# Encoder in a language-model tower: layer loop written out, a wait ahead of a weight split, max subtraction by 32-row quarters

## Chip, cores and metric

One core of a Trainium2 chip (trn2). The metric is device time in microseconds for one execution of the whole program; lower is better.

## What is computed

The program is an encoder of six layers, then a banded attention with 16 heads, then a routed feed-forward with 16 experts. The change touches the encoder alone. Cut to it, the reference is:

```
L, D, DF, T, EPS = 6, 256, 1024, 512, 1e-05        # x: 8 sequences of 512 ids
h = embed[x] + pos_encoding(T, D)
for l in range(L):
    scores = einsum('btd,bsd->bts', h, h) / sqrt(D)
    probs = softmax(scores, axis=-1)
    mha = einsum('bts,bsd->btd', probs, h)
    h1 = layernorm(h + mha, ln1_g[l], ln1_b[l])
    ff = maximum(h1 @ W1[l] + b1[l], 0.0) @ W2[l] + b2[l]
    h = layernorm(h1 + ff, ln2_g[l], ln2_b[l])
h = h + attention(layernorm(h))
h = h + moe_ffn(layernorm(h))
```

## The kernel before

**Numbers in halves.** Every matmul operand is kept as a high half and a low half in fp32r, and a product is three matmuls (low x high, high x low, high x high: `passes`, L34 to L36).

**Steps.** The encoder works through 6 layers x 8 sequences, one sequence a step. A step (`step` on each engine) runs three things beside each other: the feed-forward of the sequence before (`up`, `down` on PE), the attention mix and first norm of its own sequence (`mix`, `residual1`, `norm1`), and the scores and exponentials of the next (`prep`: `turn_h`, `score`, `turn_scores`, `turn_max`, `less_max`). `u` counts the steps and `t` is four times as large. Each engine has its own instruction stream and the streams meet at semaphores. `schedule` writes the order: `start`, step 0, and then a layer loop `Fori` with an inner loop of three passes over two steps each, two more steps, the second with `layer_end=True`, and `split`. The sixth layer is a written-out copy behind the loop.

**The maximum.** The scores of 512 x 512 lie in four PSUM banks `ps_s`. VectorE takes the row maxima negated (`neg_max`, L512), 128 x 4 numbers, and halves them into `nm` (`halves`): L521 copies the high part to columns 0 to 3, L523 subtracts for the low part in columns 4 to 7; the other columns are zero. PE transposes `nm` (`turn_max`, L743), so that the row of PSUM partition t holds the maxima of tile t. VectorE multiplies it by the mask `own` (`row_of_max`, L532), which lets partition t and partition 4 + t through for tile t. PE adds the result to every row of the scores with a matmul by ones (`less_max`, L748), four times, 128 rows and 512 columns each:

```
pe.matmul(ps_s[c][:, :], ones[:, :], nm_row[:, :, :].rearrange("p i t -> p (i t)"), start=False,
          stop=True, skip_group_check=True).then_inc(less_ps, 1)
```

ScalarE then takes the exponentials and their high halves (L415, L418), VectorE the low halves (`exp_low`, L537). PE's order at the end of a step is score(3), down(0), turn_max, down(1), the four less_max, down(2), down(3), and the next step's up(0) and mix(0).

**Weights.** W1 and W2 of the next layer are in SBUF long before they are used. At the end of a layer ScalarE makes the high halves (L451, L455), and GpSimd the low ones: `split_w1` (L324) in two halves of 128 x 1024 and `split_w2` (L330) of 128 x 2048. GpSimd's order in such a step is: eight `hid_low` with four `rstd1` between them, `v_low`, `add_bias2` (h1b, L310), split_w1 half 0, two `rstd2` (L339), split_w1 half 1, two rstd2, split_w2. The second norm on VectorE (`residual2`, ending in L607, and `norm2`, ending in L619) waits for the rstd2.

Of the kernel before, what the change touches and what calls it, by code (L numbers as in the profile page):

```python
# [12 lines left out]
F32 = mybir.dt.float32  # L13
# [3 lines left out]
ALU = mybir.AluOpType  # L17
ACT = mybir.ActivationFunctionType
AX_X = mybir.AxisListType.X

P = 128
LAYERS, D, DF, V = 6, 256, 1024, 8000
BATCH, T = 8, 512
TT = T // P
# [45 lines left out]
def encoder(nc, ins, both, state, hidden, sorted_x):  # L70
# [5 lines left out]
    with ctx:  # L76
        def sb(name, shape, dt=F32):
            return ctx.enter_context(nc.sbuf_tensor(name, shape, dt))

        def sem(name):  # L80
            return ctx.enter_context(nc.semaphore(name))

        ident, x_tok, y_tok = both.ident, both.x, both.y
# [8 lines left out]
        e_hi, e_lo = sb("exp_hi", [P, TT, T], F32R), sb("exp_lo", [P, TT, T], F32R)  # L92

        nm = sb("nm", [P, P], F32R)
        own = sb("own", [P, TT, P])

        upper = [sb("upper0", [P, 3, P]), sb("upper1", [P, 2, P])]
        nm_row = sb("nm_row", [P, TT, P], F32R)
        ones = sb("ones", [P, P], F32R)
# [12 lines left out]
        negmax, rinv = sb("negmax", [P, TT]), sb("rinv", [P, TT])  # L112
# [4 lines left out]
        ps_s = [ctx.enter_context(nc.psum_tensor(f"ps_s{i}", [P, T], F32)) for i in range(TT)]  # L117
# [18 lines left out]
        fixed_ready, own_ready = sem("fixed_ready"), sem("own_ready")  # L136
# [5 lines left out]
        nm_hi_ready, nm_ready, nm_ps, nm_row_ready = sem("nm_hi_ready"), sem("nm_ready"), sem("nm_ps"), sem("nm_row_ready")  # L142
# [16 lines left out]
        def schedule(eng, start, step, split):  # L159


            start()
            step(0, 0, 0, 1, 0, 0, 1, ffn=False)

            def six_steps(l):
                with eng.Fori(0, 3) as p:
                    step(8 * l + 2 * p + 1, 32 * l + 8 * p + 4, 1, 2 * p + 2, l, l, 4 * l + p + 2)
                    step(8 * l + 2 * p + 2, 32 * l + 8 * p + 8, 0, 2 * p + 3, l, l, 4 * l + p + 2)

            with eng.Fori(0, LAYERS - 1) as l:  # L170
                six_steps(l)
                step(8 * l + 7, 32 * l + 28, 1, 0, l, l, 4 * l + 5)
                step(8 * l + 8, 32 * l + 32, 0, 1, l + 1, l, 4 * l + 5, layer_end=True)
                split(8 * l + 8, 32 * l + 32, l + 1)
            l = LAYERS - 1
            six_steps(l)
            step(8 * l + 7, 32 * l + 28, 1, 0, l, l, None, prep=False)
            step(8 * l + 8, 32 * l + 32, 0, 1, l, l, None, attn=False, prep=False)
# [110 lines left out]
        def _(pool):  # L289
# [8 lines left out]
            def v_low(u, t, par, n):  # L298

                wait(pool, mha_ps, t + 4)  # L300
                pool.wait_ge(v_hi_ready, u + 2)
                pool.tensor_tensor(v_lo[:, :, 0:D], hraw[1 - par][:, :, :], v_hi[:, :, 0:D].bitcast(F32),
                                   ALU.subtract).then_inc(v_lo_ready, 1)

            def add_bias2(u, t, par, lf):

                pool.wait_ge(h1_ready, t)
                pool.wait_ge(ln2_in, (lf + 1) * 48)
                pool.wait_ge(x2_ready, X2 + t - 4)
                pool.tensor_tensor(h1b[:, :, :], h1[1 - par][:, :, :], b2[:, :].unsqueeze(1).broadcast_to([P, TT, D]),  # L310
                                   ALU.add).then_inc(h1b_ready, 1)

            def hid_low(t, f):
                pool.wait_ge(hid_hi_ready, 2 * t - 8 + f + 1)
                if f == 0:
                    wait(pool, ff_ps, t - 4)
                pool.tensor_tensor(hid_lo[:, f, :], hid[f % 2][:, :], hid_hi[:, f, :].bitcast(F32),  # L317
                                   ALU.subtract).then_inc(hid_lo_ready, 1)

            def split_w1(l, half):  # L320

                pool.wait_ge(w1_hi_ready, 2 * l + half + 1)
                sl = slice(half * DF // 2, (half + 1) * DF // 2)
                pool.tensor_tensor(w1_lo[:, :, sl], w1_raw[:, :, sl], w1_hi[:, :, sl].bitcast(F32),  # L324
                                   ALU.subtract).then_inc(w1_lo_ready, 1)
# [7 lines left out]
            def rstd1(t, i):  # L333
                pool.wait_ge(ve1_ready, t + i + 1)
                pool.tensor_tensor(rs1[:, i:i + 1], ve1[:, i:i + 1], minus_half[:, :], ALU.pow).then_inc(rs1_ready, 1)  # L335
# [5 lines left out]
            def first_step():  # L341

                rstd1(0, 0)
                gather(6, (1, 2))
                rstd1(0, 1)
                gather(6, (3,))
                gather(7, (0,))
                rstd1(0, 2)
                gather(7, (1, 2))
                rstd1(0, 3)  # L350
                split_w1(0, 0)
                v_low(0, 0, 0, 1)
                split_w1(0, 1)
                gather(7, (3,))
                split_w2(0)

            def step(u, t, par, b, la, lf, n, attn=True, ffn=True, prep=True, layer_end=False):
                if not ffn:
                    first_step()
                    return  # L360
                for f in range(KF):
                    hid_low(t, f)

                    if f in (0, 2, 4, 6):
                        rstd1(t, f // 2)
                if prep:
                    v_low(u, t, par, n)
                add_bias2(u, t, par, lf)
                if layer_end:
                    split_w1(lf + 1, 0)  # L370
                rstd2(t, 0)
                rstd2(t, 1)
                if layer_end:
                    split_w1(lf + 1, 1)
                rstd2(t, 2)
                rstd2(t, 3)
# [127 lines left out]
        def _(dve):  # L504
# [10 lines left out]
            def halves(u, t):  # L515

                dve.wait_ge(negmax_ready, t + 8)
                wait(dve, nm_ps, u + 1)
                if isinstance(u, int) and u == -1:
                    dve.wait_ge(fixed_ready, 5)  # L520
                dve.tensor_copy(nm[:, 0:TT], negmax[:, :]).then_inc(nm_hi_ready, 1)  # L521
                dve.wait_ge(nm_hi_ready, u + 2)
                dve.tensor_tensor(nm[:, TT:2 * TT], negmax[:, :], nm[:, 0:TT].bitcast(F32),  # L523
                                  ALU.subtract).then_inc(nm_ready, 1)

            def row_of_max(u, t):

                dve.wait_ge(nm_ps, u + 2)
                wait(dve, less_ps, t + 4)
                if isinstance(u, int) and u == -1:  # L530
                    dve.wait_ge(own_ready, 1)
                dve.tensor_tensor(nm_row[:, :, :], ps_nm.unsqueeze(1).broadcast_to([P, TT, P]), own[:, :, :],  # L532
                                  ALU.mult).then_inc(nm_row_ready, 1)

# [95 lines left out]
            def start():  # L630

                dve.wait_ge(ids_in, 16)
                dve.tensor_scalar(neg[:, :], ids[:, :], 0, V, ALU.is_lt, ALU.mult).then_inc(rows_step, 1)
                dve.wait_ge(rows_step, 1)
                dve.tensor_tensor(ids[:, :], ids[:, :], neg[:, :], ALU.add).then_inc(rows_step, 1)
                dve.wait_ge(rows_step, 2)
                dve.tensor_scalar(rows[:, :], ids[:, :], 0, V - 1, ALU.max, ALU.min).then_inc(rows_ready, 1)
                dve.wait_ge(consts_in, 32)
                dve.tensor_tensor(own[:, :, :], ident[:, 0:TT].unsqueeze(2).broadcast_to([P, TT, P]),
                                  ident[:, TT:2 * TT].unsqueeze(2).broadcast_to([P, TT, P]),  # L640
                                  ALU.add).then_inc(own_ready, 1)
                dve.memset(ve2[:, :], EPS).then_inc(x2_ready, X2)
                add_positions(0)
                for j in range(2):
                    hT_low(-1, j)
                add_positions(1)
                neg_max(-1, -4, 0)
                add_positions(2)
                for i in range(1, TT):
                    neg_max(-1, -4, i)  # L650
                halves(-1, -4)
                row_of_max(-1, -4)
                add_positions(3)
                for c in range(TT):
                    exp_low(-4, c)
                add_positions(4)
# [57 lines left out]
        def _(pe):  # L714
# [30 lines left out]
            def less_max(u, t, c):  # L745
                if c == 0:
                    pe.wait_ge(nm_row_ready, u + 2)
                pe.matmul(ps_s[c][:, :], ones[:, :], nm_row[:, :, :].rearrange("p i t -> p (i t)"), start=False,  # L748
                          stop=True, skip_group_check=True).then_inc(less_ps, 1)

            def mix(u, t, i):
# [1387 lines left out]
```

## Time and profile before

| | us |
|---|---|
| median of 3 runs | 2778.17 |
| lowest, highest | 2776.72, 2781.05 |
| the profiled execution | 2776.54 |
| its span, first to last instruction | 2774.6 |

| engine | busy us | share |
|---|---|---|
| PE (matmul) | 2464.5 | 89% |
| PEld (weight load) | 2261.3 | 82% |
| VectorE (DVE) | 2132.9 | 77% |
| GpSimd (POOL) | 1492.7 | 54% |
| ScalarE (ACT) | 1375.2 | 50% |

The encoder is the first two thirds of the span. A matmul's duration in a row covers the time until its result has left the array, so consecutive ones overlap; what one costs PE is the distance from its start to the next start. A row that ends in brackets tells how long the engine stood idle before it and who ended that. L12 is line 12 of the kernel. PEclk is the granted share of TensorE's clock.

### The profile page before, as it was taken

The numbers are of one execution on the slowest core, as the hardware profiler recorded it, in microseconds if no ns is written. First come the engines' busy times: TensorE is split into PE (matmuls) and PEld (weight loads), VectorE is DVE, ScalarE is ACT, GpSimd is POOL, SyncE is SP. The second block draws the span as 40 slices with busy tenths as digits, with TensorE's granted clock in tenths as the row PEclk, the third lists the DMA queues.
The fourth block names the chain that finished last, engine by engine and source line by source line (L and its number), as shares of the span: only waits on it lengthen the run. The fifth ranks groups of instructions, "written<-read, shape, count | busy, mean of one in ns | idle before, by whom it ended". The sixth has DMA issues, their size and how long they took to land. (4 is left out here: it accounts for less than half of the span.)

```text
span 2774.6 us, 62721 instructions
## 1 busy us (share of the span) xinstructions
PE 2464.5 (89%) x21988; PEld 2261.3 (82%) x21988; DVE 2132.9 (77%) x5307; ACT 1375.2 (50%) x2649; POOL 1492.7 (54%) x1401
## 2 busy tenths in 40 slices
PE   4999999999999999999999999858777686389997
PEld 3899989998999899988998899857666675289896
DVE  5777787778777877788777877647888888556878
ACT  2555545555555555554555555437554444155542
POOL 7555565556555655565556655544223266271545
PEclk8999999999999999999999999979999888599999
DMA  5110011101110101002100002022001022496854
GB/s 126 67 46 30 12 53 46 45 19 53 46 45 19 46 31 45 31 21 67 45 30 20 22 15 72 16 72 65 25 25 40 25 70 82 160 317 195 253 178 159
DMA packets 130651, 189.87 MB, mean 68 GB/s; under 512 B 13424, under 2 KB 105072, under 8 KB 130416
## 3 DMA queue, kind: packets, MB, share of 16 engines
q1 hardware_dynamic: 116592, 149.00, 16.1%
q0 software_dynamic: 13824, 37.77, 4.6%
q8 instruction: 144, 2.36, 0.3%
q14 instruction: 91, 0.75, 0.1%
HBM read 86.05 MB, written 74.97 MB: 58 GB/s over the span
## 5 line engine op out<-in xcount | busy, mean ns | idle before, releaser
L317 POOL TENSOR_TENSOR hid_lo<-hid,hid_hi 128x512 fp32r<-128x512 f32 x384 | 504.4, 1321 | 65.1 <-ACT hid_hi L410 61.3
L405 ACT ACTIVATE hid<-ps_hid,b 128x512 f32<-128x512 f32 x384 | 264.5, 689 | 444.7 <-PE ps_hid L36 409.3
L34 PE MATMUL ps_hid<-w_hi,hid_lo 128*128 128x256 f32 x1536 | 443.6, 289 | 3.6 <-POOL hid_lo L317 3.6
L36 PE MATMUL ps_hid<-w_hi,hid_hi 128*128 128x256 f32 x1536 | 435.8, 284 | 0.0
L35 PE MATMUL ps_hid<-w_lo,hid_hi 128*128 128x256 f32 x1536 | 435.8, 284 | 0.0
L339 POOL TENSOR_TENSOR rs<-ve,minus_half 128x1 f32<-128x1 f32 x192 | 131.8, 686 | 521.4 <-DVE ve L607 521.4
L34 PE MATMUL ps_hid<-h1T_hi,w_lo 128*128 128x512 f32 x768 | 309.5, 403 | 10.7 <-issue 8.1
L35 PE MATMUL ps_hid<-h1T_lo,w_hi 128*128 128x512 f32 x768 | 305.5, 398 | 0.0
L36 PE MATMUL ps_hid<-h1T_hi,w_hi 128*128 128x512 f32 x768 | 301.5, 393 | 0.0
L34 PEld LDWEIGHTS ps_hid<-w_hi,hid_lo 128*128 128x128 f32 x1536 | 296.3, 193 | 5.9 <-POOL hid_lo L317 4.1
L35 PEld LDWEIGHTS ps_hid<-w_lo,hid_hi 128*128 128x128 f32 x1536 | 295.9, 193 | 2.1
L36 PEld LDWEIGHTS ps_hid<-w_hi,hid_hi 128*128 128x128 f32 x1536 | 295.3, 192 | 0.0
L415 ACT ACTIVATE ps_s<-ps_s 128x512 f32<-128x512 f32 x192 | 113.3, 590 | 327.6 <-PE ps_s L748 327.6
L410 ACT ACTIVATE hid_hi<-hid 128x512 fp32r<-128x512 f32 x384 | 242.8, 632 | 15.1
L619 DVE SCALAR_TENSOR_TENSOR state<-x,rs,be 128x256 f32 (+1 forms) x192 | 160.8, 838 | 92.5 <-POOL rs L339 87.0
L34 PE MATMUL ps_m<-v_hi,exp_lo 128*128 128x258 f32 x768 | 220.5, 287 | 5.2 <-DVE exp_lo L537 5.2
L35 PE MATMUL ps_m<-v_lo,exp_hi 128*128 128x258 f32 x768 | 219.1, 285 | 0.0
L36 PE MATMUL ps_m<-v_hi,exp_hi 128*128 128x258 f32 x768 | 217.4, 283 | 0.0
L335 POOL TENSOR_TENSOR rs<-ve,minus_half 128x1 f32<-128x1 f32 x196 | 134.2, 685 | 142.9 <-DVE ve L553 141.2
L562 DVE SCALAR_TENSOR_TENSOR h<-x,rs,be 128x256 f32<-128x256 f32 x192 | 163.0, 849 | 53.4 <-POOL rs L335 49.9
L1864 POOL DMA_INDIRECT f_back<-sorted_z,r_row x128 | 121.9, 952 | 147.2 <-DMA sorted_z<-f_zb 81.0
L34 PEld LDWEIGHTS ps_hid<-h1T_hi,w_lo 128*128 128x128 f32 x768 | 144.7, 188 | 36.7 <-issue 8.9
(279 smaller groups left out, 7253.9 us busy)
## 6 DMA issues: line engine op xcount, KB each, us to landing
hraw<-state SPq DMA_DIRECT2D x48, 512.0 KB, 3.0
sorted_x<-zeros SPq DMA_DIRECT2D x20, 1024.0 KB, 5.4
f_xb<-sorted_x SPq DMA_DIRECT2D x80, 256.0 KB, 4.2
sorted_z<-f_zb SPq DMA_DIRECT2D x80, 256.0 KB, 3.2
w_raw<-in_w SPq DMA_DIRECT2D x12, 1024.0 KB, 10.4
w_raw<-in_moe SPq DMA_DIRECT2D x48, 128.0 KB, 2.4
y_dram<-a_y SPq DMA_DIRECT2D x8, 512.0 KB, 2.9
w_raw<-y_dram SPq DMA_DIRECT2D x8, 512.0 KB, 6.1
```

The source lines that it names most:

```text
L34: pe.matmul(out, a[1], b[0], start=first, stop=False)
L35: pe.matmul(out, a[0], b[1], start=False, stop=False)
L36: return pe.matmul(out, a[0], b[0], start=False, stop=last)
L317: pool.tensor_tensor(hid_lo[:, f, :], hid[f % 2][:, :], hid_hi[:, f, :].bitcast(F32), ALU.subtract).then_inc(hid_lo_ready, 1)
L335: pool.tensor_tensor(rs1[:, i:i + 1], ve1[:, i:i + 1], minus_half[:, :], ALU.pow).then_inc(rs1_ready, 1)
L339: pool.tensor_tensor(rs2[:, i:i + 1], ve2[:, i:i + 1], minus_half[:, :], ALU.pow).then_inc(rs2_ready, 1)
L405: act.activation(hid[f % 2][:, :], ps_hid[f % 2][:, :], ACT.Relu, bias=b1[:, f:f + 1]).then_inc(hid_ready, 1)
L410: act.activation(hid_hi[:, f, :], hid[f % 2][:, :], ACT.Copy).then_inc(hid_hi_ready, 1)
L415: act.activation(ps_s[c][:, :], ps_s[c][:, :], ACT.Exp).then_inc(exp_ready, 1)
L562: dve.scalar_tensor_tensor(out=h1[par][:, i, :], in0=x1[:, i % 2, :], scalar=rs1[:, i:i + 1], in1=be1[:, :], op0=ALU.mult, op1=ALU.add).th ...
L619: dve.scalar_tensor_tensor(out=state[:, bass.ds(at, 1), i, :].rearrange("p b d -> p (b d)"), in0=x2[:, i % 2, :], scalar=rs2[:, i:i + 1], ...
L1864: pool.indirect_dma_start(out=back[t % 3][:, j, :], out_offset=None, in_=sorted_z[t // TILES], in_offset=bass.IndirectOffsetOnAxis(ap=rout ...
```

## The change

Four edits. The layer loop in `schedule` becomes a Python loop, so that its body stands five times in each engine's program; the inner loop of three passes stays. At a layer's end GpSimd waits for `nm_ready`, which VectorE's L523 raises, before it splits the first half of W1. `halves` writes the high and low maxima four times, into columns 0 to 7 of each quarter of 32 columns of `nm`, so that the transpose puts them into the partitions of each quarter. `less_max` for bank c reads only the 32 partitions of quarter c, and `own` becomes a mask that repeats in each quarter, with a small sum `own_rows` for it at the start.

```diff
         nm = sb("nm", [P, P], F32R)
+        nm_parts, own_rows = nm[:, :].rearrange("p (r a) -> p r a", r=TT), sb("own_rows", [P, P // TT])
...
-            with eng.Fori(0, LAYERS - 1) as l:
+            for l in range(LAYERS - 1):
                 six_steps(l)
...
                 if layer_end:
+
+                    pool.wait_ge(nm_ready, u + 2)
                     split_w1(lf + 1, 0)
...
-                dve.tensor_copy(nm[:, 0:TT], negmax[:, :]).then_inc(nm_hi_ready, 1)
+                again = negmax[:, :].unsqueeze(1).broadcast_to([P, TT, TT])
+                dve.tensor_copy(nm_parts[:, :, 0:TT], again).then_inc(nm_hi_ready, 1)
                 dve.wait_ge(nm_hi_ready, u + 2)
-                dve.tensor_tensor(nm[:, TT:2 * TT], negmax[:, :], nm[:, 0:TT].bitcast(F32),
+                dve.tensor_tensor(nm_parts[:, :, TT:2 * TT], again, nm_parts[:, :, 0:TT].bitcast(F32),
                                   ALU.subtract).then_inc(nm_ready, 1)
...
-                    dve.wait_ge(own_ready, 1)
+                    dve.wait_ge(own_ready, 2)
...
-                dve.tensor_tensor(own[:, :, :], ident[:, 0:TT].unsqueeze(2).broadcast_to([P, TT, P]),
-                                  ident[:, TT:2 * TT].unsqueeze(2).broadcast_to([P, TT, P]),
+                dve.tensor_reduce(own_rows[:, :], ident[:, :].rearrange("p (r a) -> p a r", r=TT), AX_X,
+                                  ALU.add).then_inc(own_ready, 1)
+                dve.wait_ge(own_ready, 1)
+                dve.tensor_tensor(own[:, :, :], own_rows[:, 0:TT].unsqueeze(2).broadcast_to([P, TT, P]),
+                                  own_rows[:, TT:2 * TT].unsqueeze(2).broadcast_to([P, TT, P]),
                                   ALU.add).then_inc(own_ready, 1)
...
-                pe.matmul(ps_s[c][:, :], ones[:, :], nm_row[:, :, :].rearrange("p i t -> p (i t)"), start=False,
+
+                part = slice(P // TT * c, P // TT * (c + 1))
+                pe.matmul(ps_s[c][:, :], ones[part, :], nm_row[part, :, :].rearrange("p i t -> p (i t)"), start=False,
                           stop=True, skip_group_check=True).then_inc(less_ps, 1)
```

GpSimd at the end of a layer, before: h1b, the two halves of W1's split with two rstd2 behind each, W2's split, and the jump back to the layer loop's head (L170, L166).

```order
L310 TENSOR_TENSOR h1b<-h_1,b 128x1024 [waits x2_ready,ln2_in,h1_ready]
L322 ISA
L324 TENSOR_TENSOR w_lo<-w_raw,w_hi 128x2x512 [waits w1_hi_ready]
L339 TENSOR_TENSOR rs<-ve,minus_half 128x1 [waits ve2_ready] x2
L322 REGISTER_ALU
L324 TENSOR_TENSOR w_lo<-w_raw,w_hi 128x2x512 [waits w1_hi_ready]
L339 TENSOR_TENSOR rs<-ve,minus_half 128x1 [waits ve2_ready] x2
L329 REGISTER_ALU
L330 TENSOR_TENSOR w_lo<-w_raw,w_hi 128x2048 [waits w2_hi_ready]
L170 REGISTER_ALU
L170 COMPARE_AND_BRANCH
L166 UNCONDITIONAL_BRANCH
```

The same place now (L311, L325, L340, L331 are the lines that were L310, L324, L339, L330).

```order
L311 TENSOR_TENSOR h1b<-h_1,b 128x1024 [waits x2_ready,ln2_in,h1_ready]
L325 TENSOR_TENSOR w_lo<-w_raw,w_hi 128x2x512 [waits w1_hi_ready,nm_ready]
L340 TENSOR_TENSOR rs<-ve,minus_half 128x1 [waits ve2_ready] x2
L325 TENSOR_TENSOR w_lo<-w_raw,w_hi 128x2x512 [waits w1_hi_ready]
L340 TENSOR_TENSOR rs<-ve,minus_half 128x1 [waits ve2_ready] x2
L331 TENSOR_TENSOR w_lo<-w_raw,w_hi 128x2048 [waits w2_hi_ready]
L167 UNCONDITIONAL_BRANCH
```

The order of the work is the same; the first split has one wait more, and the compare-and-branch of the layer loop is gone.

PE at the same place, before: the last matmuls of down(3), the layer loop's branch, and up(0) of the next step.

```order
L34 MATMUL ps_hid<-w_hi,hid_lo 128x256
L35 MATMUL ps_hid<-w_lo,hid_hi 128x256
L36 MATMUL ps_hid<-w_hi,hid_hi 128x256
L170 REGISTER_ALU
L170 COMPARE_AND_BRANCH
L166 UNCONDITIONAL_BRANCH
L166 ISA
L790 ISA
```

And now:

```order
L34 MATMUL ps_hid<-w_hi,hid_lo 128x256
L35 MATMUL ps_hid<-w_lo,hid_hi 128x256
L36 MATMUL ps_hid<-w_hi,hid_hi 128x256
L167 UNCONDITIONAL_BRANCH
L167 ISA
L799 ISA
```

What is left is the branch into the inner loop of the next layer, which stands right behind it. All of PE's program grows from 6413 rows to 10086.

## Rows read from the trace of the kernel before

**Rows 1.** Windows: stretch, its length, busy us by engine, PEclk, DMA share, GB/s
```profile
209.20:244.80 35.60, 35.60 (x244) 32.96 (x243) 27.17 (x75) 18.60 (x31) 20.43 (x18) 1.00 0.13 44
...
354.00:394.50 40.50, 37.58 (x242) 34.34 (x242) 35.95 (x76) 20.48 (x32) 27.76 (x21) 0.96 0.24 77
```
**Rows 2.** Timeline of PE, L743 alone: start us, us, engine, line, operation
```profile
102.82 0.33 PE L743 MATMUL ps_m<-ident,nm 128*128 128x128 f32 x1
...
316.56 0.27 PE L743 MATMUL ps_m<-ident,nm 128*128 128x128 f32 x1
...
354.08 0.33 PE L743 MATMUL ps_m<-ident,nm 128*128 128x128 f32 x1 [1.75 <-DVE nm L523]
...
394.59 0.33 PE L743 MATMUL ps_m<-ident,nm 128*128 128x128 f32 x1
...
1739.79 0.27 PE L743 MATMUL ps_m<-ident,nm 128*128 128x128 f32 x1
```
**Rows 3.** Timelines of VectorE and GpSimd: plain step, then a layer's end
```profile
316.07 0.16 DVE L523 TENSOR_TENSOR nm<-negmax,nm 128x4 fp32r<-128x4 f32 x1
...
318.61 0.16 DVE L607 TENSOR_TENSOR ve<-mv,ve 128x1 f32<-128x1 f32 x1
...
351.71 2.31 DVE L523 TENSOR_TENSOR nm<-negmax,nm 128x4 fp32r<-128x4 f32 x1
...
351.61 2.40 POOL L324 TENSOR_TENSOR w_lo<-w_raw,w_hi 128x1024 fp32r<-128x1024 f32 x1
```
**Rows 4.** Timelines of PE and VectorE: first and fifth layer boundary
```profile
365.87 0.49 PE L34 MATMUL ps_hid<-h1T_hi,w_lo 128*128 128x512 f32 x1 [1.92 <-issue]
...
369.06 4.80 DVE L619 SCALAR_TENSOR_TENSOR state<-x,rs,be 128x256 f32<-128x256 f32 x1 [0.51 <-POOL rs L339]
...
1521.14 0.33 PE L743 MATMUL ps_m<-ident,nm 128*128 128x128 f32 x1 [1.76 <-DVE nm L523]
...
1536.13 4.80 DVE L619 SCALAR_TENSOR_TENSOR state<-x,rs,be 128x256 f32<-128x256 f32 x1 [0.51 <-POOL rs L339]
...
1557.03 0.55 PE L769 MATMUL ps_m<-ident,h 128*128 128x128 f32 x3 [1.79 <-DVE h L562]
...
1561.67 0.33 PE L743 MATMUL ps_m<-ident,nm 128*128 128x128 f32 x1
```
**Rows 5.** Timelines of VectorE and GpSimd: what may be held, and idle time
```profile
11.79 1.23 DVE L627 TENSOR_TENSOR state<-state,pos 128x1024 f32<-128x1024 f32 x1 [6.16 <-DMA state<-in_embed,rows]
...
227.51 0.17 DVE L543 RECIPROCAL rinv<-ps_m 128x1 f32<-128x1 f32 x1 [0.33 <-PE ps_m L36]
...
311.27 2.20 POOL L302 TENSOR_TENSOR v_lo<-hraw,v_hi 128x1024 fp32r<-128x1024 f32 x1
...
311.40 0.69 DVE L568 TENSOR_TENSOR h1T_lo<-ps_s,h1T_hi 128x512 fp32r<-128x512 f32 x1 [1.28 <-ACT h1T_hi L430]
```
**Rows 6.** Timeline of PE around the four L748 of a plain step
```profile
319.43 0.28 PE L36 MATMUL ps_hid<-w_hi,hid_hi 128*128 128x256 f32 x1
319.55 1.09 PE L748 MATMUL ps_s<-nm_row,ones 128*128 128x512 f32 x4
320.48 0.28 PE L34 MATMUL ps_hid<-w_hi,hid_lo 128*128 128x256 f32 x1
```
**Rows 7.** Timeline of PE in the attention, around tiles of 64 by 64
```profile
1949.58 0.26 PE L35 MATMUL a_ps_c<-a_wg_lo,r_w_lo 128*128 128x16 f32 x1
1949.70 0.26 PE L36 MATMUL a_ps_c<-a_wg_hi,r_w_lo 128*128 128x16 f32 x1
1949.88 1.10 PE L1625 MATMUL a_ps_s<-a_kf,a_qm 64*64 64x128 f32 x32
1950.92 0.39 PE L34 MATMUL a_ps_c<-a_wo_hi,r_w_lo 128*128 128x256 f32 x1
1951.14 0.28 PE L35 MATMUL a_ps_c<-a_wo_lo,r_w_lo 128*128 128x256 f32 x1
...
1951.83 1.06 PE L1634 MATMUL a_ps_p<-ident,a_s 128*128 128x128 f32 x8
```

## The prediction

> **What bounds the kernel now.** I read the granted clock first: it is 1.00 in a plain step of the encoder [rows 1], so PE works at its 2.4 GHz level there. Then the stretches. In a plain encoder step PE is busy for 35.60 of 35.60 us and VectorE for 27.17: PE is the bound [rows 1]. In the stretch behind a layer's end PE falls to 37.58 of 40.50 and VectorE rises to 35.95.
>
> Then PE's timeline, with the transpose of the halves, L743, as a milestone, since each step has one. From 102.82 to 1739.79 there are 45 intervals of three kinds [rows 2]. Five of them, A, hold a layer's last step: 316.56 to 354.08, 37.52 us, and L743 waits 1.75 us for L523. Five, B, follow: 354.08 to 394.59, 40.51 us. The other 35 come to (1636.97 - 5 x 37.52 - 5 x 40.51)/35 = 35.62 us each.
>
> What makes A long stands in the two rows of L523 and the row of L324 [rows 3]. Halving the maxima takes 0.16 us when GpSimd is quiet and 2.31 us when GpSimd's split of W1's first half (351.61, 2.40 us) runs. VectorE's subtraction reads two operands from SBUF; it ends when the split ends. PE stands behind it.
>
> B is made by the same meeting, later and longer: the norm's L619 takes 4.80 us under the split of W2 [rows 4]. VectorE is then late for the whole step.
>
> **Part 1: GpSimd waits for the halving.** At a layer's end the split now starts behind L523, which ends at 351.71 + 0.16 = 351.87, instead of at 351.61, and ends near 354.3. L523 takes 0.16 us, and PE gets it before it has done down(0), so the 1.75 us go. What is queued behind the wait on GpSimd are the four rstd2, the second half of W1 and W2. The first rstd2 needs VectorE's L607, which in a plain step comes 2.05 us behind L743 (316.56 to 318.61) [rows 2, 3]. With L743 at 354.08 - 1.75 = 352.33 that is 354.38, just behind the end of the moved split, so neither waits for the other. What VectorE does in between reads PSUM (L532, L600) or one operand; such an operation is not held: L568 takes its 0.69 us in the middle of GpSimd's 2.20 us v_lo [rows 5]. So row_of_max can run beside the split. Worth 5 x 1.75 = **8.7 us**, and B starts earlier without getting longer. Bounds: nothing, if VectorE is held elsewhere for as long, and 5 x (37.52 - 35.62) = 9.5.
>
> **Part 2: the layer loop written out.** At the jump back to the loop's head PE has an idle time of 1.92 us that ends in "issue" at 365.87 [rows 4]; by the code there are four such jumps. Written out, PE runs on into new code. The last iteration is an experiment that the trace already holds: the exit from the loop falls through, nothing jumps, and up(0) comes without such a gap. Yet B is 1561.67 - 1521.14 = 40.53 us there, against 40.51 with the jump [rows 2, 4]. The time comes back as waits for VectorE, the last one 1.79 us at 1557.03, because L619 is held 4.80 us there as well. So I take **0 us**. The ends are 4 x 1.92 = 7.7 us gained, and a loss of the same size if new code has to be fetched late at each layer. The last layer, itself a written-out copy, keeps the plain step, which speaks against a loss. The Trainium skill (Runtime: NRT & Kernel Launch, Instruction fetch mechanics) says that a taken branch whose target lies outside the loaded window forces a fetch, and that kernels therefore prefer full unrolling; row 365.87 agrees on the stall, the two B intervals do not agree that it costs the span anything.
>
> **Part 3: max subtraction in quarters.** Four L748 now take four issue slots of 0.23 us, 319.55 to 320.48 = 0.93 [rows 6]. After the change each has its own 32 rows and its own PSUM bank, so they can run together. The nearest rows are L1625 of the attention, 64 x 64 tiles [rows 7]. 32 of them take (1.10 - 0.27)/31 = 0.027 us each, 0.107 for four; one full matmul of 128 columns takes (1.06 - 0.27)/7 = 0.11 (L1634). Tiles side by side do run together, and four cost as one. Changing the tiling costs too. Going in, 0.18 us instead of 0.11 ahead of the first tile (1949.70 to 1949.88): +0.07. Coming out, the last tile starts at 1950.71 and the full matmul at 1950.92: 0.21 instead of 0.11, +0.10. The full matmul's own weights were not loaded ahead, so its successor comes after 0.22 instead of the 0.12 between two of 256 columns [rows 6]: +0.10. The same is to be paid for the tiles' own weights going in: +0.10. New price: 0.23 for the four, 0.02 for their starts one behind the other (no more than the 0.027 between L1625's), 0.07 + 0.10 + 0.10 + 0.10: 0.62 or 0.63. Against 0.93 that saves 0.30 us a step, taken as 0.295.
>
> It counts where PE is the bound: 35 plain intervals and 5 A, so 40 x 0.295 = **11.8 us**. In B VectorE sets the end, so nothing there. Does another engine become the bound? VectorE's nearest wait for PE in a plain step is 0.33 us (227.51) [rows 5], just above 0.30, and the next ones are longer. So it holds. Bounds: four together with free changes of tiling, 0.93 - 0.25 = 0.68 x 40 = 27 us gained; four one after another with their weights exposed, 4 x 0.33 + 0.27 = 1.59, so 0.66 x 40 = 26 us lost. I stay near the L1625 rows, the only tiled ones that change from and to full matmuls in a busy stretch.
>
> The Trainium skill (TensorE: Matmul & The Clock Gate, Measured speedup vs the span model) gives 3.07x for four row tiles of 32 rows and 512 columns: by it the four would take 0.93/3.07 = 0.30 us and the gain would be 0.63 x 40 = 25 us. Its page TensorEngine Tiling (Array Packing), Key Properties, says that a change of tiling mode drains TensorE; the rows 7 agree, with 0.07 to 0.10 us each way, and that is the term that takes half of it.
>
> **Small edits.** The halving writes 16 elements a partition instead of 4, twice. Between 4 elements in 0.16 us and 512 in 0.69 (L568) [rows 3, 5] 12 more are 0.013 us, and in a plain step L523 ends at 316.23 while L743 starts at 316.56 [rows 2, 3]; where PE does wait for it (B) it costs 5 x 0.03 = 0.15. The new sum for own_rows at the start, at most the 0.69 us of a 512-element operation, lies in 6.16 us of idle time before 11.79 [rows 5]. Both at nothing. If that cover were gone they would cost 2 us together.
>
> **Sum.** The profiled execution took 2776.54 us. 2776.5 - 8.7 - 0 - 11.8 = 2756.0. The median of the runs is 2778.17, 1.6 above the profiled one, so I forecast **2757.6**.
>
> **Rivals.**
> 1. *Row quarters run fully together and changing is cheap* (L1625 changes from very short matmuls, a longer one may cover it). Gain 0.68 x 40 + 8.7 = 36: 2742. Chance 0.12.
> 2. *Only two quarters write at once.* L1625's four tiles fill two halves of the output partitions; here each writes all 128. Then 2 x 0.23 + 0.39 = 0.85, saved 0.08 x 40 = 3: 2778.2 - 8.7 - 3 = 2766. Chance 0.14.
> 3. *The loop's stall is on the path after all*: with the halving no longer late, PE may lead VectorE in B. 4 x 1.92 = 7.7 more: 2750. Against it: B alike with and without the jump. Chance 0.10. This is also what the Trainium skill's rule on taken branches (Runtime: NRT & Kernel Launch, Instruction fetch mechanics) would make of it.
> 4. *Slower.* The quarters run one after another, since each loads its own weights and the loads are not hidden in this tiling. Place: L748, 48 times; price +0.66 us a step, +26 us; it decides from 8.7/40 = 0.22 us a step upward. 2778.2 - 8.7 + 26 = 2796. Against it: L1625 reloads for each of its matmuls and still keeps 0.027. Chance 0.07.
> 5. *The halving is held anyway*, by h1b or another operation of GpSimd ahead of the split, or row_of_max is held by the moved split: part 1 gives 0 and only part 3 counts: 2778.2 - 11.8 = 2766. Chance 0.07.
>
> My forecast keeps 0.50. Its own range is 2752 to 2763. The range over the cases is 2740 to 2773: it takes in 1, 2, 3 and 5 and leaves out the slower one and the tails. 0.2%, about what a measurement of this kernel can tell from no change, is 5.6 us, so faster means under 2772.6. Faster 0.87; within 0.2% 0.06, for two shortfalls together (2 with 5); slower 0.07.
>
> **What would show it.** Right: L523 at 0.16 to 0.2 us in all 48; A at 35.5; plain intervals at 35.3; B still 40.5 and no "issue" gap at its head; the four quarters start within 0.05 us and the next full matmul follows the first of them after about 0.4 us. Wrong: plain intervals at 35.6 or longer (part 3), a new long L532 or L607 next to the split (part 1), B below 39 (part 2).

## The result and the profile after

The change makes the kernel faster: 2757.4 us in the median (2755.41 to 2761.15) against 2781.05 us (2776.72 to 2787.87) for the kernel before in the same session, a ratio of 0.9916 with a 95% interval of 0.9899 to 0.9934. The forecast of 2757.6 stood against an earlier median of 2778.17: it forecast 0.74% less, and 0.84% was measured. The profiled execution's span fell from 2774.6 to 2753.5 us.

The layer-end step and the step behind it come first: windows of the changed kernel over one A and one B (the columns are those of [rows 1]).

```profile
315.62:350.87 35.25, 35.25 (x244) 32.48 (x243) 28.89 (x75) 20.38 (x33) 20.68 (x19) 1.00 0.04 16
350.87:391.27 40.40, 36.27 (x244) 32.46 (x242) 35.99 (x75) 20.49 (x32) 29.84 (x21) 1.00 0.22 76
```

In A PE is now busy for 35.25 of 35.25 us: it has become a plain step. B has hardly moved, and VectorE is as busy in it as before [rows 1].

VectorE at the layer's end (L525, L527, L536, L611 are the old L521, L523, L532, L607), then GpSimd, then PE at the transpose of the halves, now L750:

```profile
350.09 0.32 DVE L525 CAST nm<-negmax 128x16 fp32r<-128x16 f32 x1
350.45 0.18 DVE L527 TENSOR_TENSOR nm<-negmax,nm 128x16 fp32r<-128x16 f32 x1
351.18 0.69 DVE L536 TENSOR_TENSOR nm_row<-ps_m,own 128x512 fp32r<-128x512 f32 x1 [0.56 <-PE ps_m L750]
...
352.92 0.19 DVE L611 TENSOR_TENSOR ve<-mv,ve 128x1 f32<-128x1 f32 x1
```

```profile
347.98 2.40 POOL L311 TENSOR_TENSOR h1b<-h,b 128x1024 f32<-128x1024 f32 x1
350.70 2.40 POOL L325 TENSOR_TENSOR w_lo<-w_raw,w_hi 128x1024 fp32r<-128x1024 f32 x1 [0.32 <-DVE nm L527]
```

```profile
350.75 0.28 PE L36 MATMUL ps_hid<-w_hi,hid_hi 128*128 128x256 f32 x1
350.88 0.27 PE L750 MATMUL ps_m<-ident,nm 128*128 128x128 f32 x1
```

GpSimd waits 0.32 us for the halving, which takes 0.18 us instead of 2.31 [rows 3]. The transpose follows its predecessor by 0.13 us and has no wait. The split, 350.70 to 353.10, holds neither L536 nor L611: the one takes its usual 0.69 us in the middle of it, the other, which starts 0.18 us before its end, 0.19. L525, the copy of the high part, takes 0.32 us instead of a plain step's 0.18 and ends with GpSimd's h1b (347.98 + 2.40); L521 took 0.29 at this place in the kernel before, so that is little more, and PE has no wait.

PE around the four quarters of a plain step:

```profile
283.23 0.28 PE L36 MATMUL ps_hid<-w_hi,hid_hi 128*128 128x256 f32 x1
283.44 0.51 PE L757 MATMUL ps_s<-nm_row,ones 32*128 32x512 f32 x4
283.87 0.38 PE L34 MATMUL ps_hid<-w_hi,hid_lo 128*128 128x256 f32 x1
284.10 0.28 PE L35 MATMUL ps_hid<-w_lo,hid_hi 128*128 128x256 f32 x1
```

Four matmuls of 512 columns are done 0.51 us after the first has begun, 1.09 before [rows 6]. The block, from the start of the full matmul ahead of them (L36) to the start of the second one behind them (L35), is 284.10 - 283.23 = 0.87 us. Before it was 320.48 - 319.43 to the first one behind, and 0.12 more to the second: 1.17.

All runs were read by the distance from one transpose of the halves to the next, 45 intervals, and their sum, called the stretch here. The start ahead of it and the attention and experts behind it have nearly the same work in all these kernels, yet in the profiled executions they take anything from 101 to 105 and from 1033 to 1043 us, so the stretch tells small effects better than the span does. "First plain behind B" in the tables is the median of the first four of these intervals; the fifth lies in the last layer, which is a written-out copy in every kernel here.

| kernel | stretch | plain (median) | A | the five B | first plain behind B |
|---|---|---|---|---|---|
| before | 1636.97 | 35.61 | 37.52 | 40.51 | 35.67 |
| changed | 1613.90 | 35.25 | 35.25 | 40.40, 40.42, 41.92, 40.40, 40.42 | 35.32 |

Of the 23.1 us, A gives 5 x 2.27 = 11.4 (1.91 of each is the wait, 0.36 the quarters) and the plain intervals 35 x 0.36 = 12.6. The B together are 1.0 longer, by the one of 41.92. From the stretch to the span 2.0 us are lost again: 1.2 in the start, 0.7 behind it.

### The profile page after: what moved, and what is told of

Read it like the earlier page. It is cut to its first block and busy times, and to the rows that moved or that the text cites. A ratio compares the mean times of both kernels' runs of the same rounds, so it can differ in the third digit from the quotient of the medians.

```text
span 2753.5 us, 62005 instructions
## 1 busy us (share of the span) xinstructions
PE 2446.4 (89%) x21988; PEld 2236.8 (81%) x21988; DVE 2127.2 (77%) x5308; ACT 1375.2 (50%) x2649; POOL 1498.5 (54%) x1401
## 5 line engine op out<-in xcount | busy, mean ns | idle before, releaser
L318 POOL TENSOR_TENSOR hid_lo<-hid,hid_hi 128x512 fp32r<-128x512 f32 x384 | 511.7, 1345 | 51.5 <-ACT hid_hi L413 50.7
L35 PE MATMUL ps_hid<-w_lo,hid_hi 128*128 128x256 f32 x1536 | 436.3, 284 | 0.0
L36 PE MATMUL ps_hid<-w_hi,hid_hi 128*128 128x256 f32 x1536 | 435.7, 284 | 0.0
L340 POOL TENSOR_TENSOR rs<-ve,minus_half 128x1 f32<-128x1 f32 x192 | 130.8, 681 | 510.9 <-DVE ve L611 510.4
L35 PE MATMUL ps_hid<-h1T_lo,w_hi 128*128 128x512 f32 x768 | 302.7, 394 | 0.0
L36 PE MATMUL ps_hid<-h1T_hi,w_hi 128*128 128x512 f32 x768 | 301.5, 393 | 0.0
L35 PEld LDWEIGHTS ps_hid<-w_lo,hid_hi 128*128 128x128 f32 x1536 | 296.1, 193 | 0.0
L36 PEld LDWEIGHTS ps_hid<-w_hi,hid_hi 128*128 128x128 f32 x1536 | 295.7, 192 | 0.0
L623 DVE SCALAR_TENSOR_TENSOR state<-x,rs,be 128x256 f32 (+1 forms) x192 | 159.8, 832 | 92.1 <-POOL rs L340 86.6
L35 PE MATMUL ps_m<-v_lo,exp_hi 128*128 128x258 f32 x768 | 218.5, 285 | 0.0
L36 PE MATMUL ps_m<-v_hi,exp_hi 128*128 128x258 f32 x768 | 218.2, 284 | 0.0
L336 POOL TENSOR_TENSOR rs<-ve,minus_half 128x1 f32<-128x1 f32 x196 | 132.6, 676 | 136.7 <-DVE ve L557 132.1
L566 DVE SCALAR_TENSOR_TENSOR h<-x,rs,be 128x256 f32<-128x256 f32 x192 | 162.0, 844 | 52.6 <-POOL rs L336 49.2
```

Source lines behind the costliest of these rows:

```text
L35: pe.matmul(out, a[0], b[1], start=False, stop=False)
L36: return pe.matmul(out, a[0], b[0], start=False, stop=last)
L340: pool.tensor_tensor(rs2[:, i:i + 1], ve2[:, i:i + 1], minus_half[:, :], ALU.pow).then_inc(rs2_ready, 1)
L566: dve.scalar_tensor_tensor(out=h1[par][:, i, :], in0=x1[:, i % 2, :], scalar=rs1[:, i:i + 1], in1=be1[:, :], op0=ALU.mult, op1=ALU.add).th ...
L623: dve.scalar_tensor_tensor(out=state[:, bass.ds(at, 1), i, :].rearrange("p b d -> p (b d)"), in0=x2[:, i % 2, :], scalar=rs2[:, i:i + 1], ...
```

## Experiments

**E1 to E4: each part alone, and the change without its written-out loop.**

E1, the kernel before with the wait alone:

```diff
                 if layer_end:
+                    pool.wait_ge(nm_ready, u + 2)
                     split_w1(lf + 1, 0)
```

> The kernel before with one edit alone: GpSimd waits for nm_ready before it splits the first half of W1; loop and max subtraction as before. Theory (the wait gives the 1.9 us that PE lost behind the held halving, at five layer ends, and nothing else moves): L523 0.16 us in all 48 steps, intervals A 35.6 instead of 37.52, B 40.5 as before, plain intervals 35.61, span about 9.5 us shorter (2765). Rival (VectorE is only held elsewhere, at L607 beside the moved split): B grows by as much as A shrinks, span 2774.

E2, the kernel before with the loop written out alone:

```diff
-            with eng.Fori(0, LAYERS - 1) as l:
+            for l in range(LAYERS - 1):
```

> The kernel before with the layer loop written out and nothing else. Theory (the 1.9 us fetch stall at four boundaries is covered by VectorE, which is held by the weight splits): no idle time ending in issue at the head of a layer, B still 40.5, A still 37.5, span within 2 us of 2774.6. Rival (the stall was on the path): B 38.6 at four boundaries, span 7.7 us shorter. Second rival (new code is fetched late): idle times of PE in the plain steps, span longer.

E3, quarters alone (the changed kernel, with the loop and without the wait):

```diff
-            for l in range(LAYERS - 1):
+            with eng.Fori(0, LAYERS - 1) as l:
...
-                    pool.wait_ge(nm_ready, u + 2)
```

> The change without the wait and without the written-out loop: only the halving into four quarters and the four max subtractions on 32 rows each. Theory (each PE-bound interval loses 0.36 us, as the changed kernel's 35.25 against 35.61 shows): plain intervals 35.25, A 37.5 minus nothing or 0.36, depending on whether VectorE or PE sets L743 there; if the halving is still held until the split ends, A is 37.2 to 37.5. B 40.5. Span 12.6 to 14.5 us shorter: 2760 to 2762. Rival (the quarters only help together with the wait): less than 10 us.

E4, wait and quarters, with the loop:

```diff
-            for l in range(LAYERS - 1):
+            with eng.Fori(0, LAYERS - 1) as l:
```

> The change with the layer loop kept as a loop. Theory (writing out gives nothing): plain intervals 35.25, A 35.25, B 40.4 with an idle time of about 1.9 us ending in issue at its head, span within 2 us of the changed kernel's 2753.5. Rival (now that the halving is not late the stall is on the path): B 42, span 8 us longer, 2761.

| | median us | ratio to before | stretch | plain | A | the five B |
|---|---|---|---|---|---|---|
| E1 wait | 2770.3 | 0.9953 (0.9936 to 0.9969) | 1627.65 | 35.61 | 35.61 | 40.56 |
| E2 loop | 2785.38 | 1.0009 (0.9998 to 1.002) | 1638.25 | 35.61 | 37.54 | 41.68, 40.52, 40.50, 40.53, 40.52 |
| E3 quarters | 2774.85 | 0.9971 (0.9959 to 0.9984) | 1630.64 | 35.25 | 37.75 | 41.59, 40.45, 40.44, 40.47, 42.01 |
| E4 wait and quarters | 2765.1 | 0.9936 (0.992 to 0.9953) | 1620.32 | 35.25 | 35.66 | 40.71, 40.71, 40.73, 40.74, 42.30 |

E1: A falls to 35.61 exactly, 1.91 us each. The 1.75 of the wait's row is only the idle time, and it counts from the end of the matmul ahead. PE in the kernel before:

```profile
352.05 0.28 PE L36 MATMUL ps_hid<-w_hi,hid_hi 128*128 128x256 f32 x1
354.08 0.33 PE L743 MATMUL ps_m<-ident,nm 128*128 128x128 f32 x1 [1.75 <-DVE nm L523]
```

In a full stream the next matmul would start 0.12 us behind L36's start, beside the last 0.16 of its 0.28 us. It starts 2.03 behind it, so 1.91 are lost: the idle time and those 0.16. PE at the loop's head still stalls in E1, and in E2 it doesn't. First E1, then E2:

```profile
363.87 0.49 PE L34 MATMUL ps_hid<-h1T_hi,w_lo 128*128 128x512 f32 x1 [1.94 <-issue]
```

```profile
365.99 0.28 PE L36 MATMUL ps_hid<-w_hi,hid_hi 128*128 128x256 f32 x1
366.11 0.40 PE L34 MATMUL ps_hid<-h1T_hi,w_lo 128*128 128x512 f32 x1
```

E3 missed what was expected of it, 12.6 to 14.5 us: its plain intervals fall by 0.36, which would be 12.6 us over 35, but the stretch falls by 6.3 alone. A, in which the halving is still held, gives 1.2 back (37.75 for 37.52), the B give 2.4 (205.0 for 202.6 over five, two of them 1.1 and 1.6 us longer than the others), and most of the rest lies in the first plain step behind B (35.84 for 35.67).

E2 removes the stall and gains nothing: B stays at 40.50 to 40.53 in four of five. Part 2 alone is worth 0, as forecast. But E4, expected within 2 us of the change, is 6.4 us of stretch behind it (1620.32 against 1613.90), though only its loop differs. In company the written-out loop is worth something, and mostly not at B's head: A is 0.41 longer in E4, B 0.3, and the first plain step behind B 0.51 (35.83 against 35.32), except for the fifth, in the written-out last layer (35.26). So the next pair asked which engine's loop costs this.

**E7 and E8: whose loop?** The loop is written out on VectorE alone (E7), or everywhere but on VectorE (E8).

```diff
-        def schedule(eng, start, step, split):
+        def schedule(eng, start, step, split, written=False):
...
-            for l in range(LAYERS - 1):
-                six_steps(l)
...
+            def layer(l):
+                six_steps(l)
...
+            if written:
+                for l in range(LAYERS - 1):
+                    layer(l)
+            else:
+                with eng.Fori(0, LAYERS - 1) as l:
+                    layer(l)
...
-            schedule(dve, start, step, lambda u, t, l: None)
+            schedule(dve, start, step, lambda u, t, l: None, written=True)
```

In E8 the last line stands in the schedules of PE, ScalarE and GpSimd instead.

> The changed kernel with the layer loop kept on PE, ScalarE and GpSimd and written out on VectorE alone. Theory (what the loop costs in the changed kernel is VectorE's register arithmetic ahead of the norm, which lets GpSimd's operation go first and holds two norms 1.4 to 1.6 us; PE's fetch stall is covered): first interval behind B 35.3 instead of 35.83, A 35.25 instead of 35.66, B about 40.4, issue gap of PE still there, stretch of 45 intervals near 1614. Rival (PE's stall or the loop on the other engines is what costs): A 35.66 and 35.8 stay.

> The reverse: the changed kernel with the layer loop written out on PE, ScalarE and GpSimd and kept on VectorE. Theory: no issue gap on PE, yet A 35.66 and the first interval behind B 35.8, as with the loop everywhere. Rival: A 35.25 and 35.3 as in the changed kernel.

| | median us | ratio to before | stretch | A | the five B | first plain behind B |
|---|---|---|---|---|---|---|
| E7 | 2755.42 | 0.9916 (0.99 to 0.9933) | 1614.16 | 35.25 | 41.99, 40.49, 40.51, 40.49, 40.49 | 35.31 |
| E8 | 2762.32 | 0.9946 (0.9927 to 0.9964) | 1622.54 | 35.66 to 35.68 | 42.13, 42.09, 40.60, 40.58, 42.09 | 35.8 |

E7 has the whole gain although PE, looped, keeps its stall, which makes a B 0.1 us longer at most. PE's row at the head of the second layer:

```profile
359.31 0.49 PE L34 MATMUL ps_hid<-h1T_hi,w_lo 128*128 128x512 f32 x1 [2.09 <-issue]
```

E8 has none of it; three of its B are also 1.5 us longer by TensorE's clock (see the last section). The 6 us hang on VectorE's loop. What it does there is seen in the first norm (L557, L562, L566) of a layer's last step. VectorE in the changed kernel:

```profile
334.51 0.16 DVE L557 TENSOR_TENSOR ve<-mv,ve 128x1 f32<-128x1 f32 x1
334.59 0.48 DVE L562 SCALAR_TENSOR_TENSOR x<-x,mv,g 128x256 f32<-128x256 f32 x1
335.10 0.48 DVE L566 SCALAR_TENSOR_TENSOR h<-x,rs,be 128x256 f32<-128x256 f32 x1
335.51 0.48 DVE L562 SCALAR_TENSOR_TENSOR x<-x,mv,g 128x256 f32<-128x256 f32 x1
336.02 1.48 DVE L566 SCALAR_TENSOR_TENSOR h<-x,rs,be 128x256 f32<-128x256 f32 x1
```

VectorE and then GpSimd in E4:

```profile
333.41 0.16 DVE L557 TENSOR_TENSOR ve<-mv,ve 128x1 f32<-128x1 f32 x1
333.92 0.48 DVE L562 SCALAR_TENSOR_TENSOR x<-x,mv,g 128x256 f32<-128x256 f32 x1 [0.34 <-issue]
334.44 0.48 DVE L566 SCALAR_TENSOR_TENSOR h<-x,rs,be 128x256 f32<-128x256 f32 x1
334.84 1.56 DVE L562 SCALAR_TENSOR_TENSOR x<-x,mv,g 128x256 f32<-128x256 f32 x1
336.43 1.40 DVE L566 SCALAR_TENSOR_TENSOR h<-x,rs,be 128x256 f32<-128x256 f32 x1
```

```profile
333.65 0.55 POOL L336 TENSOR_TENSOR rs<-ve,minus_half 128x1 f32<-128x1 f32 x1 [0.20 <-DVE ve L557]
334.83 2.72 POOL L318 TENSOR_TENSOR hid_lo<-hid,hid_hi 128x512 fp32r<-128x512 f32 x2 [0.62 <-ACT hid_hi L413]
```

L562 follows L557 in VectorE's order, and GpSimd's rstd (L336) is released by L557. In the changed kernel L562 starts 0.08 us behind L557's start and is first. In E4 GpSimd starts at +0.24, and L562 only at +0.51. The next L562, at 334.84, then meets GpSimd's pair of hid_low (334.83) and takes 1.56 us instead of 0.48, and the L566 behind it is held by the second of the pair. The two norms end 2.99 us behind L557's start in the change (336.02 + 1.48 - 334.51) and 4.42 us in E4 (336.43 + 1.40 - 333.41). Later PE waits in E4 for the h of a norm, which it doesn't in the changed kernel's A (PE in E4):

```profile
345.53 0.66 PE L778 MATMUL ps_m<-ident,h 128*128 128x128 f32 x4 [0.17 <-DVE h L566]
```

The kernel before has E4's loop and yet the order of the change (VectorE, then GpSimd):

```profile
335.75 0.16 DVE L553 TENSOR_TENSOR ve<-mv,ve 128x1 f32<-128x1 f32 x1
335.87 0.49 DVE L558 SCALAR_TENSOR_TENSOR x<-x,mv,g 128x256 f32<-128x256 f32 x1
```

```profile
335.99 0.78 POOL L335 TENSOR_TENSOR rs<-ve,minus_half 128x1 f32<-128x1 f32 x1 [0.35 <-DVE ve L553]
```

It starts the norm at +0.12, 0.04 later than the written-out kernel, with the loop's register arithmetic in its program, and is still ahead of GpSimd at +0.24. So those 0.04 us alone don't make the swap. By the traces it takes both VectorE's loop and the quarters: the norm starts at +0.47 to +0.50 in the last step of all five layers of the loop in E3, E4 and E8, which have both, E3 without the wait; it starts at about +0.12 in the kernel before and in E1, which have no quarters, and at +0.08 in the change and E7, where VectorE has no loop. Code that arrives late isn't it either: in E8 no transfer of code runs in the 5 us ahead of any of the five. What in this pair turns the order round stays open. What is shown is that the swap comes with VectorE's loop and that the swapped order ends the two norms 1.4 us later; that this delay makes up the whole 6.4 us is argued.

**E5 and E6: do the quarters really run together?** E5 lets all four matmuls read the same 32 rows (the rows of every quarter are alike), E6 gives them two halves of 64 rows by turns, with a mask that counts each maximum once.

```diff
-                part = slice(P // TT * c, P // TT * (c + 1))
+                part = slice(0, P // TT)
```

```diff
-                part = slice(P // TT * c, P // TT * (c + 1))
+                part = slice(P // 2 * (c % 2), P // 2 * (c % 2) + P // 2)
```

> The changed kernel with all four max subtractions reading the same quarter, partitions 0 to 31, so that they share one row group and cannot run beside each other. Theory (the 0.36 us a step come from four quarters running together): the four are 0.33 us or more apart, their block takes 1.3 us or more instead of 0.93, plain intervals 36.0 or longer. Rival (the gain comes from 32 rows being cheaper than 128): plain intervals stay at 35.25.

> The changed kernel with the max subtraction on halves of 64 partitions, two row groups in turn; the mask keeps one of the two copies in each half. Theory (matmuls in different row groups run together, those in the same one do not): two pairs, block about 0.23 to 0.33 us longer than with quarters, plain intervals 35.5 to 35.6. Rival (two at a time is all that PSUM takes, quarters included): plain intervals 35.25, as with quarters.

PE in E5, then in E6:

```profile
285.23 0.28 PE L36 MATMUL ps_hid<-w_hi,hid_hi 128*128 128x256 f32 x1
285.44 1.19 PE L757 MATMUL ps_s<-nm_row,ones 32*128 32x512 f32 x4
286.56 0.38 PE L34 MATMUL ps_hid<-w_hi,hid_lo 128*128 128x256 f32 x1
286.79 0.28 PE L35 MATMUL ps_hid<-w_lo,hid_hi 128*128 128x256 f32 x1
```

```profile
283.35 0.28 PE L36 MATMUL ps_hid<-w_hi,hid_hi 128*128 128x256 f32 x1
283.56 0.73 PE L757 MATMUL ps_s<-nm_row,ones 64*128 64x512 f32 x4
284.23 0.39 PE L34 MATMUL ps_hid<-w_hi,hid_lo 128*128 128x256 f32 x1
284.45 0.28 PE L35 MATMUL ps_hid<-w_lo,hid_hi 128*128 128x256 f32 x1
```

| | block | plain interval | stretch | ratio to before |
|---|---|---|---|---|
| before, 128 rows | 1.17 | 35.61 | 1636.97 | |
| changed, four quarters | 0.87 | 35.25 | 1613.90 | 0.9916 |
| E6, two halves by turns | 1.10 | 35.49 | 1626.33 | 0.9967 (0.9956 to 0.9979) |
| E5, one quarter four times | 1.56 | 35.93 | 1647.02 | 1.002 (1.0003 to 1.0036) |

The stretches and ratios of the last two rows also hold five (E5) and three (E6) B that are some 1.5 us longer, with a lower granted clock, so the block and the plain interval are what to compare. With the same tile four times the matmuls stand one behind another again, 1.19 us for the four, and the gain of the quarters is gone and more: 35.93 against 35.61. Small tiles alone don't pay; lying side by side does. Pairs are between the two. The interval follows the block but is always 0.05 to 0.07 us shorter than it says (-0.36 for -0.30, -0.12 for -0.07, +0.32 for +0.39). That part is in none of the tiles and comes with the rest of the edit; it is spread over the step's other matmuls in pieces of about 0.01 us, and its cause stays open.

**E9 and E10: the hold that makes B long.** VectorE's L623 still takes 4.74 us under GpSimd's split of W2, as L619 did [rows 4]. In the changed kernel:

```profile
365.80 4.74 DVE L623 SCALAR_TENSOR_TENSOR state<-x,rs,be 128x256 f32<-128x256 f32 x1 [0.51 <-POOL rs L340]
```

E9 gives this split to VectorE itself, behind its second norm, and E10 the second half of W1's split too.

```diff
-            schedule(pool, start, step, lambda u, t, l: split_w2(l))
+            schedule(pool, start, step, lambda u, t, l: None)
...
-            schedule(dve, start, step, lambda u, t, l: None)
+            def split_w2(l):
+                dve.wait_ge(w2_hi_ready, l + 1)
+                dve.tensor_tensor(w2_lo[:, :, :], w2_raw[:, :, :], w2_hi[:, :, :].bitcast(F32),
+                                  ALU.subtract).then_inc(w2_lo_ready, 1)
+
+            schedule(dve, start, step, lambda u, t, l: split_w2(l))
```

> The changed kernel with the split of W2 moved from GpSimd to VectorE, behind norm2 of the last tile at a layer's end. Theory (B is long because L623, the norm, is held 4.75 us under GpSimd's 4.65 us split): VectorE pays 2.4 us for the subtraction itself (twice the 1.23 us of 128x1024), L623 is back at 0.49, so VectorE is ahead by 1.9 us, and GpSimd's hid_low comes in time, which takes away PE's wait of 1.7 us; B 38.2 to 38.7 instead of 40.4, stretch of 45 intervals 1604 to 1606. Rival (B is set by the late hid_low on ScalarE and PE, not by VectorE): B 37 or less. Rival (the held norm costs nothing because VectorE waits later anyway): B 42.

> The kernel with W2's split on VectorE, and the second half of W1's split moved there too, behind norm2 of the second tile. Theory: the norm held 2.55 us is back at 0.49 for 1.2 us of subtraction, so another 0.8 us in B: 37.4 to 37.9, stretch 1600 to 1602. Rival (exp_low, now 1.2 us later, holds mix(0) on PE): B no shorter than with W2 alone.

E9: 2754.99 us, ratio 0.9905 (0.9889 to 0.9922), stretch 1609.34, B 39.29 in four of five and 40.87 in one. VectorE and then PE:

```profile
365.42 1.42 DVE L623 SCALAR_TENSOR_TENSOR state<-x,rs,be 128x256 f32<-128x256 f32 x1 [0.51 <-POOL rs L340]
366.76 2.28 DVE L720 TENSOR_TENSOR w_lo<-w_raw,w_hi 128x2048 fp32r<-128x2048 f32 x1
```

```profile
385.11 0.66 PE L783 MATMUL ps_m<-ident,h 128*128 128x128 f32 x4 [2.41 <-DVE h L566]
```

The hold is 1.42 instead of 4.74, since a hid_low now stands where the split stood. VectorE pays 2.28 us for the split, and B gains 1.1, less than the 1.7 to 2.2 expected. Something else still makes VectorE late in B, which these runs don't separate: PE waits 2.41 us for its h.

E10 missed: 2758.99 us, ratio 0.9914 (0.9897 to 0.993), stretch 1610.71, B 39.85 to 39.94 instead of the 37.4 to 37.9 expected. PE's rows show why:

```profile
384.24 0.66 PE L785 MATMUL ps_m<-ident,h 128*128 128x128 f32 x4 [2.37 <-DVE h L564]
...
387.16 0.42 PE L34 MATMUL ps_hid<-w_hi,hid_lo 128*128 128x256 f32 x1
387.38 0.41 PE L35 MATMUL ps_hid<-w_lo,hid_hi 128*128 128x256 f32 x1
...
389.08 0.28 PE L35 MATMUL ps_hid<-w_lo,hid_hi 128*128 128x256 f32 x1
389.20 0.28 PE L36 MATMUL ps_hid<-w_hi,hid_hi 128*128 128x256 f32 x1
```

After 2.37 us without work the matmuls come every 0.21 us instead of every 0.12, and return to 0.12 by 389: TensorE ran at the lower of its two levels, 1.2 GHz, in between (granted clock 0.50 from 387 to 388). All five B had such a phase, with a mean clock of 0.96. Beside E9's one B with that clock, 40.87 us, they are 0.9 to 1.0 shorter, so by that comparison the second move would have paid without it. Yet E9's PE idled 2.41 us in the B shown, no less than here, and its clock stayed at 1.00.

**E11 and E12: the change and E9 once more**, five rounds each in one session, with the same code.

> The changed kernel once more, for comparison with the version with W2's split on VectorE on the same chip: ratio to the kernel before 0.9916 within its interval, stretch of 45 intervals 1614 us, give or take 1.5 us for each layer boundary at which PE's clock is granted at 1.2 GHz for a while.

> The version with W2's split on VectorE once more. Theory: stretch 1609 to 1611, 3 to 5 us ahead of the changed kernel, 0.1 to 0.2%, at the edge of what the runs can tell. Rival: no difference in the whole program, as the rest of it varies by more.

E11: 2759.27 us, ratio 0.9921 (0.9907 to 0.9934), stretch 1613.76. E12: 2759.49 us, ratio 0.992 (0.9907 to 0.9933), stretch 1610.64. In the stretch E9's form is 3.1 to 4.6 us better each time, and in the whole program, where both ran side by side (E11, E12), the two can't be told apart. There is no version here that beats the change by a measurable amount.

## Why the prediction came out

The forecast of 2757.6 us met 2757.4, and that is closer than its terms were: the kernel before took 2.9 us more when it ran beside the changed one than in the runs that the forecast started from, so the change gained 23.7 us and not 20.6. Parts 1 and 3 hold by their mechanism, part 2 doesn't.

**Part 1, the wait: mechanism right, size a little low.** The term was 5 x 1.75 = 8.7; E1 shows 5 x 1.91 = 9.5, the prediction's own upper bound. The step that was mis-sized is the price of the wait: it took the idle time of the row, and the 0.16 us of overlap with the matmul ahead are lost too. None of the feared holds came: L536 and L611 run beside the moved split. The Trainium skill (SBUF — State Buffer, Who interferes with whom) says that VectorE contends with GpSimd with two inputs in SBUF, or in its two-port modes, and not with one at most outside them, and that the one who starts first keeps the port to its end. The rows agree: 0.69 us for L536, which reads PSUM and SBUF, under the split; 4.74 for L623, which reads two SBUF tensors.

**Part 2, the loop: "I take 0 us" holds for the stall and fails for the change.** Alone it is 0 (E2), and in B the stall is covered all but 0.1 us (E7 keeps it), so rival 3, the stall on the path, is out. The row read was PE's, and the engine that mattered was VectorE: with wait and quarters made, writing out VectorE's loop is worth 6.4 us of stretch (E4, E7, E8). The kernel before had nothing of the kind to hide: with the same loop its norm starts at +0.12, ahead of GpSimd, and so does E1's. The loss arises only beside the quarters. The prediction read the loop's worth from the kernel before and carried it over to the changed one, whose other edits move when VectorE and GpSimd meet. Its sign for part 2, B below 39, couldn't have shown this: most of the loss sat in A and in the plain step behind B.

**Part 3, the quarters: mechanism and block right, interval too low.** The block fell by the 0.30 us that [rows 6, 7] gave, though two of its terms missed by 0.08 us in opposite directions: going in costs 0.09 (0.21 instead of 0.12) and not 0.17, and from the first quarter to the next full matmul it is 0.43 and not 0.35. That they cancel is luck. The quarters' own starts, all four within 0.01 us, and E6 rule out rival 2 (two at a time), and E5 shows that lying side by side is the source. The interval fell by 0.36, so the term was 14.4 and not 11.8, by the open 0.06 us a step. Rival 4's price, 0.66 a step, was too high as well: one after another costs 0.32 (E5). There the four start 0.34, 0.23 and 0.23 us apart, and the rows of the weight loads show the later ones made ahead. The Trainium skill's 3.07x for four row tiles (TensorE: Matmul & The Clock Gate, Measured speedup vs the span model) isn't reached among full matmuls: from the first of the four to the next full matmul it is 0.93 us before and 0.43 after, a factor of 2.2.

**The sum** was near partly by luck. Parts 1 and 3 gave 3.4 us more than their terms. The written-out loop kept them whole: by the forecast's terms a kernel with the loop kept would have gained the same 20.5 us, and E4 gained 16.7 of stretch, where the change gained 23.1. Against the 3.4 stood 1.0 in the B and 2.0 outside the stretch. The signs: L527 at 0.18 us, plain at 35.25 and A at 35.25 for 35.3 and 35.5, B at 40.4, no issue gap, next full matmul 0.43 us behind the first quarter.

## What to carry to other kernels

A GpSimd operation of some us that may start at any time belongs behind VectorE's short operation on two SBUF tensors, if PE waits for that one; a wait of 0.32 us bought 1.9. A wait of PE costs its idle time and the overlap with the matmul ahead, here 1.75 + 0.16. Matmuls that read few rows and write different banks pay when each has rows of its own, and not when they share them. An edit that was free alone (the loop, 0 us) can be worth 6.4 us beside another one, so measure it again in company, and on each engine by itself.

## What the runs showed of the hardware

Which of two short operations goes first can matter more than either: in E4, with L562 at +0.51 us behind GpSimd's rstd instead of at +0.08 ahead of it, the two norms end with operations of 1.56 and 1.40 us, where the changed kernel has 0.48 and 1.48, and A is 0.41 longer.

TensorE's clock can fall where PE's idle time is hardly different. The changed kernel's PE idles before the transposes of h (L778) in each B; this is the third, then the windows behind the first and the third:

```profile
961.09 0.66 PE L778 MATMUL ps_m<-ident,h 128*128 128x128 f32 x4 [1.85 <-DVE h L566]
```

```profile
387.10:392.80 5.70, 5.70 (x50) 5.63 (x49) 4.90 (x11) 0.60 (x1) 3.87 (x2) 1.00 0.00 0
961.50:967.20 5.70, 5.70 (x38) 5.70 (x37) 3.82 (x8) 0.60 (x1) 3.91 (x2) 0.70 0.00 1
```

After 1.83 us of idle time at 386.62 the granted clock stayed at 1.00; after 1.85 at 961.09 it was 0.70 in the next 5.7 us, with 38 matmuls instead of 50, and this B took 41.92 us instead of 40.40. VectorE, which had been the late one, waited 1.90 us for the transpose:

```profile
967.56 0.69 DVE L536 TENSOR_TENSOR nm_row<-ps_m,own 128x512 fp32r<-128x512 f32 x1 [1.90 <-PE ps_m L750]
```

A B that is 1.1 to 1.6 us longer than its like, with a mean clock of 0.92 to 0.96, came once in the change, E2, E4, E7, E9 and E11, twice in E3 and E12, three times in E6 and E8, and all five of E5 (41.91) and E10 had that clock. A lower clock doesn't always cost time: in the kernel before two of the five B had 0.96 and were no longer than the rest (40.51 and 40.53). What decides whether the clock falls isn't settled by these runs.
